# A convolution, window attention and expert block: xn ahead of the low weights, matmul-made pad columns, another order of stacks, scores and weighing, and the upsampled part kept in PSUM

**Trace summary.** How to read it: one execution, slowest core, us unless ns; L and a number is a source line. 1 busy time by engine, 2 the same in 40 slices (tenths; PEclk the granted TensorE clock), 3 DMA queues, 4 the chain that set the end, 5 groups by cost and what they waited for, 6 DMA issues and landing times.

```text
span 48.2 us, 834 instructions; the slowest of 8 cores (44.1 to 48.2 us)
## 1 busy us (share of the span) xinstructions
PE 42.8 (89%) x281; PEld 31.2 (65%) x281; DVE 26.2 (54%) x101; ACT 19.8 (41%) x48; POOL 15.5 (32%) x33
## 2 busy tenths in 40 slices
PE   3999958999999999997993998899999999999800
PEld 1333248996857788775641445897389999999700
DVE  2815276765809640948008332988672068997510
ACT  0074515323272275766650213890347645454000
POOL 5902245400079999994000000004501910000000
PEclk9999999655555556999999999999999999999999
DMA  0195979999200000000000000000000000000011
GB/s 0 36 153 89 223 173 337 273 255 359 87 0 0 0 0 0 0 14 0 7 0 0 0 0 0 0 0 0 0 0 14 0 0 0 0 0 0 0 41 41
DMA packets 1731, 2.53 MB, mean 53 GB/s; under 512 B 496, under 2 KB 1488, under 8 KB 1728
## 3 DMA queue, kind: packets, MB, share of 16 engines
q1 hardware_dynamic: 1456, 2.28, 17.9%
q10 hardware_dynamic: 272, 0.21, 3.3%
HBM read 2.39 MB, written 0.10 MB: 52 GB/s over the span
## 4 chain that ended last, share of the span: by engine, by line
PE 74%; DMA 8%; DVE 8%; issue 2%; SPq 1%; ACT 1%; DVEq 0%
PE ps L844 11%; DMA wts<-in_qkv 8%; PE ps L661 5%; PE ps L801 5%; PE ps L701 5%; PE ps L654 5%; PE ps L711 4%; PE ps L832 4%; PE ps L629 4%; PE ps L726 3%; PE ps L717 3%; PE ps L835 3%; PE ps L833 3%; DVE row_max L471 3%; PE ps L663 2%
## 5 line engine op out<-in xcount | busy, mean ns | idle before, releaser
L629 PE MATMUL ps<-const-bfloat16-1.0 128*128 128x512 bf16 x22 | 7.8, 501 | 0.8 <-PEq L958 0.8
L471 DVE TENSOR_REDUCE row_max<-ps 128x4 fp32r<-128x1024 f32 x4 | 4.9, 1224 | 4.1 <-PE ps L701 4.1
L844 PE MATMUL ps<-w_sb,hid 128*128 128x96 f32 x48 | 6.6, 269 | 0.0
L844 PEld LDWEIGHTS ps<-w_sb,hid 128*128 128x128 f32 x48 | 6.1, 191 | 0.0
L388 ACT ACTIVATE hid<-ps 128x256 f32<-128x256 f32 x12 | 4.5, 384 | 3.7 <-PE ps L835 3.7
L629 PEld LDWEIGHTS ps<-const-bfloat16-1.0 128*128 128x128 bf16 x22 | 2.7, 128 | 4.2 <-issue 3.8
L337 ACT ACTIVATE probs<-ps 128x512 f32<-128x512 f32 (+1 forms) x10 | 4.5, 513 | 2.2 <-PE ps L717 2.2
L298 POOL TENSOR_TENSOR rstd<-var_eps,half_power 128x1 f32<-128x1 f32 x2 | 1.2, 608 | 11.0 <-DVE squares L538 10.9
L832 PE MATMUL ps<-t_hi,w_hi 97*128 97x256 f32 x12 | 4.2, 351 | 0.0
L295 POOL TENSOR_TENSOR w_lo<-w_sb,w_hi 97x384 fp32r<-97x384 f32 x4 | 4.0, 1000 | 0.3
L286 POOL TENSOR_SCALAR tap_w<-pw_mid,small_sb 96x97 f32<-96x97 f32 x5 | 2.6, 532 | 4.5 <-DVE pw_mid L466 4.5
(11 more groups left out here) (154 smaller groups left out, 81.5 us busy)
## 6 DMA issues: line engine op xcount, KB each, us to landing
w_sb<-in_w SPq DMA_DIRECT2D x1, 672.0 KB, 7.2
w_sb<-in_w SPq DMA_DIRECT2D x1, 576.0 KB, 7.9
upc_sb<-in_upc SPq DMA_DIRECT2D x1, 248.0 KB, 5.3
b_sb<-in_b SPq DMA_DIRECT2D x1, 192.0 KB, 7.9
choose_b<-in_choose SPq DMA_DIRECT2D x1, 112.0 KB, 4.8
small_sb<-in_small ACTq DMA_DIRECT2D x1, 103.7 KB, 3.8
out<-acc SPq DMA_DIRECT2D x2, 48.0 KB, 1.6
cst<-in_consts SPq DMA_DIRECT2D x1, 92.0 KB, 3.6
```

The source lines that it names most:

```text
L471: nc.vector.tensor_reduce(row_max[:, h:h + heads, :].rearrange("p h c -> p (h c)"), some, AX.X, ALU.max).then_inc(a_max, heads)
L629: nc.tensor.matmul(bank(k)[:, 0:blocks * P], ones(P), ones(blocks * P), start=True, stop=True)
L844: ins = nc.tensor.matmul(bank(Y[e][c])[:, C * c:C * c + C], hid[:, n, P * c:P * c + P], w2_sb[:, n, :], start=(j == 0 and (c == 0 or Y[e][ ...
```

**Old kernel.**

| what | value |
|---|---|
| time, median of 3 runs | 50.6 us (50.29 to 51.55) |
| the profiled execution: its own time | 50.0 us |
| the profiled execution: span of the slowest core, core 0 | 48.2 us, granted TensorE clock 0.894 |
| spans of cores 1 to 7 | 44.1 to 45.0 us, granted clock 0.993 to 1.000 |
| busy, core 0: PE, PEld, DVE, ACT, POOL | 42.8, 31.2, 26.2, 19.8, 15.5 us |
| core 0, granted clock from 8.4 to 12.0 us, and from 12.0 to 21.6 us | 0.55 and 0.63 |
| core 1, the same two stretches | 1.00 and 1.00 |
| core 1, stages after the last `weigh` of the second half: up_a product, second `by_token`, upb product, bias products, turning of `fine` | 0.60, 0.34, 0.60, 0.62, 0.23 us |
| core 1, `z_mid` add on VectorE | 0.43 us |
| core 1, end of the last `weigh` | 23.32 us |
| core 0, the 13 dummy matmuls at the start | from 0.78 us for 5.23 us |

**Reference program.**

```python
x = x + conv(_ln_c(x))            # below
t = tokens(x); t = t + moe(_ln_t(t))   # 4 experts, 96 -> 384 -> 96, exact GELU, top 2 of 4

# conv, C = 96, 8 heads of 12, 16 windows of 4 x 4
xc = x.reshape(B, Hc, r, Wc, r, C).mean(axis=(2, 4))      # one mean row per window
q, k, v = xc @ qkv_w.T
attn = einsum('bhqd,bhkd->bhqk', q, k) * scale
_, indices = top_k(attn, 4)                               # the windows each window looks at
xo = softmax(attn) @ v                                    # coarse result
Q, K, V = yf @ qkv_w.T                                    # all 256 tokens
a2 = softmax(Qw @ Kg.T * scale); yo = a2 @ Vg             # Kg, Vg: tokens of the chosen windows
xn = dwconv3x3(upsample4(xo), dwx_w, dwx_b)               # "the upsampled part"
z = 0.5 * xn + 0.5 * yo
z = dwconv3x3(z, dw_w, dw_b)
z = einsum('bchw,oc->bohw', z, pw_w) + pw_b
```

**Patch.**

- Start: 10 dummy matmuls in place of 13; one more behind the pooling of the second chunk. On VectorE `xn` comes ahead of both `w_lo` parts.
- Coarse scores: `kc` gets 8 more columns and a 97th row, and `qbd` a row of ones, so that the matmul itself writes the 8 pad columns beside the scores. `match_replace` and ScalarE's exponential read PSUM; the copy `sc_own` is gone.
- The centring of the pointwise weights leaves VectorE: ScalarE takes the mean by an accumulating copy, GpSimd subtracts. GpSimd also makes `x_mid`.
- TensorE's order: stacks 0, 1, 2, then the scores of pair 0, stack 3, scores of pairs 1 and 2, and then the subtracting pass of pair 0; the products that replicate the coarse result come before the last subtracting pass; all four `weigh` come before both `by_token`.
- The upsampled part stays in its PSUM bank, and the fine part is added to it there by matmuls with the identity in place of the two transposes; ScalarE's copy `up_sb` is gone, and VectorE copies the sum where it added before.

```diff
@@ -53,7 +53,7 @@
-WARM_START, WARM_MAP, WARM_NORM, WARM_NORM_LAST, WARM_ROUND = 13, 1, 5, 2, 1
+WARM_START, WARM_HEAD, WARM_MAP, WARM_NORM, WARM_NORM_LAST, WARM_ROUND = 10, 1, 1, 5, 2, 1
 TAPS_A = P // NWIN
...
@@ -127,10 +127,9 @@
         pooled = sb("pooled", [C, NWIN])
-        qbd = sb("qbd", [C, HEADS, NWIN])
-        kc = sb("kc", [C, NWIN])
+        qbd = sb("qbd", [C + 1, HEADS, NWIN])
+        kc = sb("kc", [C + 1, NWIN + 8])
         vc = sb("vc", [NWIN, C])
-        sc_own = sb("sc_own", [P, NWIN + 8])
         top = sb("top", [P, 8])
...
@@ -188,8 +186,8 @@
         SCORE_A, SCORE_B, PV = (0, 1, 4, 5, 2, 3, 2, 3), (0, 1, 4, 5, 0, 1, 2, 3), (7, 4)
-        VC_AT = TOK
-        ZT, CONV = 3, (0, 1)
+        VC_AT, SC_AT = TOK, 2 * NWIN
+        CONV = (0, 1)
         XT2, GATE, UP = (6, 7), 1, (2, 3, 4, 5)
...
@@ -276,11 +272,16 @@
             nc.gpsimd.tensor_copy(chooser[:, :, :].rearrange("p n m -> p (n m)"), choose_b[:, :]).then_inc(chooser_ready, 1)
+            pool.wait_ge(aggr_done, CHUNKS)
+            for c in range(CHUNKS):
+                nc.gpsimd.tensor_scalar(x_mid[:, c, :], xs[:, c, :], mean_var[:, c, 0:1], None, ALU.subtract).then_inc(x_centred, 1)
             nc.gpsimd.memset(z_mid[:, :, :], 0.0).then_inc(pool_set, 1)
             nc.gpsimd.memset(z_left[:, :, :], 0.0).then_inc(pool_set, 1)
             nc.gpsimd.memset(g_prob[:, :, :], -1.0).then_inc(pool_set, 1)
             pool.wait_ge(small_in, 16)
+            pool.wait_ge(pw_mean_done, 1)
+            nc.gpsimd.tensor_scalar(pw_mid[:, 0:C], pw_sb, pw_mid[:, C:C + 1], None, ALU.subtract).then_inc(pw_centred, 1)
             pool.wait_ge(pw_centred, 1)
...
@@ -317,10 +318,13 @@
             act.wait_ge(kc_psum, 1)
-            nc.scalar.activation(kc[:, :], bank(POOLED)[0:C, NWIN:2 * NWIN], ACT.Copy).then_inc(kc_done, 1)
+            act.wait_ge(coarse_set, 3)
+            nc.scalar.activation(kc[0:C, 0:NWIN], bank(POOLED)[0:C, NWIN:2 * NWIN], ACT.Copy).then_inc(kc_done, 1)
             act.wait_ge(t_parts, 1)
             nc.scalar.activation(t_all[:, :], bank(XT)[0:C, 0:TOK], ACT.Copy).then_inc(t_copied, 1)
+            act.wait_ge(small_in, 16)
+            nc.scalar.activation(pw_part[:, :], pw_sb, ACT.Copy, scale=1.0 / C, accum_out=pw_mid[:, C:C + 1]).then_inc(pw_mean_done, 1)
...
@@ -347,7 +351,7 @@
             act.wait_ge(top_neg_done, 1)
-            nc.scalar.activation(ec[:, :], sc_own[:, 0:NWIN], ACT.Exp, bias=top_neg[:, 0:1], scale=COARSE_SCALE,
+            nc.scalar.activation(ec[:, :], bank(COARSE)[:, SC_AT:SC_AT + NWIN], ACT.Exp, bias=top_neg[:, 0:1], scale=COARSE_SCALE,
                                  accum_out=ec_sum[:, 0:1]).then_inc(ec_done, 1)
...
@@ -361,8 +365,6 @@
             nc.scalar.activation(pv_sb[:, 1, :], bank(PV[1])[:, 0:TOK], ACT.Copy).then_inc(pv_copied, 1)
-            act.wait_ge(up_psum_done, 1)
-            nc.scalar.activation(up_sb[:, :, :].rearrange("c i j -> c (i j)"), bank(COARSE)[0:C, 0:TOK], ACT.Copy).then_inc(up_done, 1)
...
@@ -392,6 +394,10 @@
+            nc.vector.memset(kc[:, :], 0.0).then_inc(coarse_set, 1)
+            nc.vector.memset(qbd[C:C + 1, :, :], 1.0).then_inc(coarse_set, 1)
+            dve.wait_ge(coarse_set, 2)
+            nc.vector.memset(kc[C:C + 1, NWIN:NWIN + 8], PADV).then_inc(coarse_set, 1)
             nc.vector.memset(t2[C:C + 1, :], 1.0).then_inc(dve_set, 1)
...
@@ -410,12 +416,12 @@
-            low_weights(1, 1)
             dve.wait_ge(rstd_done, 1)
             for c in range(CHUNKS):
                 nc.vector.tensor_scalar(xn[:, c, :], xs[:, c, :], mean_var[:, c, 0:1], rstd[:, c:c + 1],
                                         ALU.subtract, ALU.mult).then_inc(xn_done, 1)
+            low_weights(1, 1)
             low_weights(0, 2)
...
@@ -425,23 +431,21 @@
             dve.wait_ge(cst_in, 16)
-            nc.vector.tensor_tensor(qbd[:, :, :], bank(COARSE)[0:C, 0:NWIN].unsqueeze(1).to_broadcast([C, HEADS, NWIN]),
+            nc.vector.tensor_tensor(qbd[0:C, :, :], bank(COARSE)[0:C, 0:NWIN].unsqueeze(1).to_broadcast([C, HEADS, NWIN]),
                                     own_rows.unsqueeze(2).to_broadcast([C, HEADS, NWIN]), ALU.mult).then_inc(qbd_done, 1)
             dve.wait_ge(sc_psum, 1)
-            dve.wait_ge(pool_set, 2)
-            nc.vector.max(top[:, :], bank(COARSE)[:, 2 * NWIN:3 * NWIN]).then_inc(top_done, 1)
-            nc.vector.tensor_copy(sc_own[:, 0:NWIN], bank(COARSE)[:, 2 * NWIN:3 * NWIN]).then_inc(sc_done, 1)
+            dve.wait_ge(pool_set, 1)
+            own = bank(COARSE)[:, SC_AT:SC_AT + NWIN + 8]
+            nc.vector.max(top[:, :], own[:, 0:NWIN]).then_inc(top_done, 1)
             dve.wait_ge(top_done, 1)
             nc.vector.memset(top[:, TOPK:8], PADV).then_inc(top_cut, 1)
             dve.wait_ge(top_cut, 1)
-            dve.wait_ge(sc_done, 1)
-            nc.vector.match_replace(chosen[:, :], top[:, :], sc_own[:, :], TAKEN).then_inc(chosen_done, 1)
+            nc.vector.match_replace(chosen[:, :], top[:, :], own, TAKEN).then_inc(chosen_done, 1)
             dve.wait_ge(chosen_done, 1)
             nc.vector.scalar_tensor_tensor(
                 out=mask[:, :, MASK_ROW:MASK_ROW + NWIN], in0=chosen[:, 0:NWIN].unsqueeze(1).to_broadcast([P, HEADS, NWIN]),
                 scalar=TAKEN, in1=neg_own.unsqueeze(2).to_broadcast([P, HEADS, NWIN]), op0=ALU.is_lt, op1=ALU.mult).then_inc(mask_done, 1)
-            nc.vector.tensor_scalar(top_neg[:, :], top[:, 0:1], -COARSE_SCALE, None, ALU.mult).then_inc(top_neg_done, 1)
...
@@ -451,19 +455,13 @@
             low_parts(1)
+            nc.vector.tensor_scalar(top_neg[:, :], top[:, 0:1], -COARSE_SCALE, None, ALU.mult).then_inc(top_neg_done, 1)
             dve.wait_ge(vc_psum, 1)
             nc.vector.tensor_copy(vc[:, :], bank(VPROJ)[0:NWIN, VC_AT:VC_AT + C]).then_inc(vc_done, 1)
             dve.wait_ge(v_psum, CHUNKS)
-            dve.wait_ge(pool_set, 3)
+            dve.wait_ge(pool_set, 2)
             nc.vector.tensor_copy(v_aug[:, :, :, 0:D], bank(VPROJ)[:, 0:CHUNKS * C].rearrange("p (c h d) -> p c h d", c=CHUNKS, h=HEADS)).then_inc(v_ready, 1)
-
-            dve.wait_ge(small_in, 16)
-            nc.vector.tensor_reduce(pw_sum[:, :], pw_sb, AX.X, ALU.add).then_inc(pw_summed, 1)
-            dve.wait_ge(pw_summed, 1)
-            nc.vector.tensor_scalar(pw_mid[:, C:C + 1], pw_sum[:, :], 1.0 / C, None, ALU.mult).then_inc(pw_mean_done, 1)
-            dve.wait_ge(pw_mean_done, 1)
-            nc.vector.tensor_scalar(pw_mid[:, 0:C], pw_sb, pw_mid[:, C:C + 1], None, ALU.subtract).then_inc(pw_centred, 1)
...
@@ -489,9 +487,6 @@
-            for c in range(CHUNKS):
-                nc.vector.tensor_scalar(x_mid[:, c, :], xs[:, c, :], mean_var[:, c, 0:1], None, ALU.subtract).then_inc(x_centred, 1)
-
             dve.wait_ge(pv_psum, 1)
...
@@ -503,11 +498,9 @@
-            dve.wait_ge(zT_psum, 1)
-            dve.wait_ge(up_done, 1)
-            dve.wait_ge(pool_set, 5)
-            nc.vector.tensor_tensor(z_mid[:, 1:1 + SIDE, :], bank(ZT)[0:C, 0:TOK].rearrange("c (i j) -> c i j", i=SIDE),
-                                    up_sb[:, :, :], ALU.add).then_inc(z_done, 1)
+            dve.wait_ge(z_psum, 1)
+            dve.wait_ge(pool_set, 4)
+            nc.vector.tensor_copy(z_mid[:, 1:1 + SIDE, :], bank(COARSE)[0:C, 0:TOK].rearrange("c (i j) -> c i j", i=SIDE)).then_inc(z_done, 1)
...
@@ -648,6 +641,7 @@
             pool_chunk(1)
+            keep_warm(WARM_HEAD, WARM_FIRST)
...
@@ -673,7 +667,8 @@
             pe.wait_ge(kc_done, 1)
-            nc.tensor.matmul(bank(COARSE)[:, 2 * NWIN:3 * NWIN], qbd[:, :, :].rearrange("c h w -> c (h w)"), kc[:, :],
+            pe.wait_ge(coarse_set, 3)
+            nc.tensor.matmul(bank(COARSE)[:, SC_AT:SC_AT + NWIN + 8], qbd[:, :, :].rearrange("c h w -> c (h w)"), kc[:, :],
                              start=True, stop=True).then_inc(sc_psum, 1)
...
@@ -738,16 +733,16 @@
             stack(1)
+            stack(2)
             scores_a(0)
-            stack(2)
+            stack(3)
             scores_a(1)
-            stack(3)
+            pe.wait_ge(kq_ready, PAIRS)
+            scores_a(2)
             pe.wait_ge(neg_ready, 1)
             pe.wait_ge(a_max, 2)
             scores_b(0)
-            pe.wait_ge(kq_ready, PAIRS)
-            scores_a(2)
             pe.wait_ge(ec_done, 1)
...
@@ -759,11 +754,6 @@
             scores_b(2)
-            pe.wait_ge(a_max, HEADS)
-            scores_b(3)
-            pe.wait_ge(v_ready, 1)
-            weigh(0, 0)
-            weigh(0, 1)
...
@@ -771,23 +761,29 @@
                              start=True, stop=True).then_inc(rep_psum, 1)
+            pe.wait_ge(a_max, HEADS)
+            scores_b(3)
+            pe.wait_ge(v_ready, 1)
+            weigh(0, 0)
+            weigh(0, 1)
             weigh(1, 0)
+            weigh(1, 1)
             by_token(0)
-            weigh(1, 1)
+            by_token(1)
             pe.wait_ge(up_a_done, 2)
```

(33 more changed lines are left out.)

**After the run.** Slower: a run takes 7.7% more time than it did.

The changed kernel takes 54.27 us (54.01 to 54.45, 4 runs) against 51.08 us (50.29 to 51.71, 4 runs) of the kernel before on the same chip: 1.077 times as long, with a 95% interval of 1.065 to 1.089. The kernel before has more than one time of its own, as the clock of some core falls in some of its runs and not in others: in 14 later runs it took 46.1 to 46.3 us seven times, 50.3 to 51.8 us five times and 54.0 to 54.2 us twice, and the four runs beside the changed kernel were all of 50.3 us or more.

The account below looks back on a forecast made before the run. The slowest core sets the time, with TensorE the bound nearly everywhere; 0.3 + 0.3 + 0.9 + 0.3 - 0.2 gives 1.6 us, so 50.6 becomes about 49.0, or about 45.5 without the low clock. Predicted 48.8 us, range 45.0 to 50.4.

Parts of the forecast that it names:

- the strongest way to the other side: At the start: 10 dummies rest TensorE longer, slow stretch sooner, longer or on more cores; 51.7 us; slower by over 2% 0.07.
- the replicating products: Before the first by_token: replication earlier, one of the moves said to remove TensorE's standstill of 0.76 us, 0.9 with a gap.
- The forecast for an unchanged clock: Whole kernel, low clock staying on one core: the terms gain 1.6 us, so 50.6 becomes about 49.0 us.
- xn earlier by 0.3 us: At the start: xn stood behind the first low weights and could go about 0.3 us earlier.
- The wait for the last maxima: TensorE's wait of 0.32 us should go, as the third pair's scores come sooner; counted as 0.3 us.
- The wait of 0.76 us at the first turning: Before the first by_token: TensorE's standstill behind VectorE's work goes; counted as 0.9 us with a gap before it.
- The tail: At the tail: identity matmuls take about 0.2 us more than the transposes they replace.
- The bias products: With a dummy matmul, 0.83 us together, they run while z_mid is copied, against a wait of some 0.5 us; gives 0.3.
- The forecast for a clean start: Whole kernel, if the low clock vanishes, as on core 1: about 45.5 us; chance one in three.

**Why the prediction was wrong.**

**The main cause.** The three dummy matmuls taken from the start cost the time. With 10 of them, begun at 0.78 us, TensorE ended them at 4.5 to 5.2 us and rested until xn and the constants were there; on six of eight cores that rest was 1.0 to 1.3 us, and their granted clock fell to half (1.2 GHz) at 7 to 9 us and stayed there for 13 to 24 us. The kernel before with 10 dummies and nothing else changed took 54.6 us, as much as the changed kernel's 54.3 us. The changed kernel with 13 dummies took 48.2 us. With the two products that replicate the coarse result put back in the changed kernel behind the first two weighings, 10 dummies begun at 0.78 us gave 54.4 us, and the same 10 begun at 1.86 us, with no rest behind them, 45.6 us (on another chip). At first the dummies begin one per 0.43 us on every core, and they go over to one per 0.22 us at a moment that differs from core to core, on some only after the last of them. The Trainium skill, page "TensorE: Matmul & The Clock Gate", section "Part 1: The HAM clock gate", says that the half rate is the default and that activity releases it; the traces agree.

**The step that failed.** The prediction took the new start as a gain of 0.3 us and as a chance of one in three that the low clock vanishes. It named what happened as the strongest way to the other side (10 dummies leave a longer rest, and the slow stretch comes on more cores and lasts longer), but gave a loss of over 2% a chance of 0.07 without a reason, and sized it at 51.7 us. One trace of the kernel before could not give that chance: its core 5 rested 1.76 us behind 13 dummies and kept its clock, and that says nothing of 10. With 10 dummies begun at 0.78 us and at most one more behind the pooling, all 18 traced cores that rested 0.65 us or more fell, and all six with 0.63 us or less did not. The size was off because the prediction added about 1 us to the time of before: core 0 of before spent 10 us at half clock, core 1 of the changed kernel 24 us, and its span is 9.0 us above the same core's with 13 dummies (52.3 against 43.3).

**How far the cause is shown.** That the three dummies make the loss is shown by putting them back in one kernel and taking them out of the other. Next to no rest was never followed by an early fall: over all traces none of the 21 cores that rested 0.13 us or less fell so. What is open is why a longer rest tells on one core and not on another. Behind 13 dummies cores rested up to 1.76 us and kept the clock, and with three more dummies behind the pooling one core fell with a rest of 0.47 us while others kept theirs with 1.0 and 1.7 us.

**What was missed: the replicating products.** The prediction counted their earlier place only as a gain. They need `xo_diag`, which VectorE makes after the last maxima; ahead of the last subtracting pass they hold up everything behind them in TensorE's order. TensorE waited 0.75 us for `xo_diag`, where before it had waited 0.3 us for the maxima. All four cores of the changed kernel that were at full clock when this wait came fell to half behind it, and so did two of eight with 13 dummies; with the products late, one of 27 fell there. Putting them late took the time from 48.2 to 45.5 us with 13 dummies. It could not help with 10 (54.4 us), since the early fall came first.

**What held, and what of it was too large: the rest of the sum.** The forecast for an unchanged clock was a gain of 1.6 us: 0.3 at the start and 1.3 from there to the convolution. The second part is read on cores at full clock, from the first projection to the convolution, as medians. The kernel before takes 18.78 us for it (seven cores). With 13 dummies and the replicating products early, as the change has them, it is 18.29 us (six cores), so 0.5 us less; with the products late 17.83 us (eight cores), 0.95 us less. Term by term:

- xn earlier by 0.3 us: the first product came at 5.5 to 6.4 us instead of 6.1 to 6.9, by medians 0.36 us earlier. The term held, though on seven of eight cores TensorE then waited for the constants' DMA and no longer for xn. It made the rest shorter, not longer: with 10 dummies and xn in its old place the rests were 0.89 to 1.75 us, with xn early 0.42 to 1.33 us.
- The wait for the last maxima (0.3 us) was to go. It did not: with the products late TensorE still waits 0.31 us for `row_max`.
- The wait of 0.76 us at the first turning is gone, as forecast; in its place stands ScalarE's copy of the second half, 0.39 us on the chain.
- The tail: the four identity products take 0.61 us against 0.23 us for the transposes, 0.4 us more where 0.2 was forecast. The bias products and a dummy do cover the copy of `z_mid`, and the convolution follows with no wait. Before, TensorE's idle wait for `z_mid` was 0.30 us behind a dummy matmul, not 0.5 us.

**The forecast for a clean start hit in part by luck.** It was 45.5 us, and the changed order with the products late and either repair of the start gave 45.5 us (13 dummies) and 45.6 us (10 begun later). But the kernel before takes 46.1 to 46.3 us in its runs without a fall, so that the 1.6 us would have given about 44.6; the gain was under 1 us. Nor is 45.5 the prediction's own sum: 50.6 less the 4.1 us between core 0 and core 1, less 1.6, is 44.9. A gain too large and a start too high cancelled. And the change as made did not lead there at all. The rest of the distance from 46.2 us to 50.3 us and more is one core's clock.

**What to carry to other kernels.**

Let the dummy matmuls run right into the first real product, on the slowest core to get its data. If fewer are wanted, begin them later rather than end them earlier: 10 begun 1.1 us later did all that 13 did. Neither their number nor the time they cover is a measure by itself. One core ran 13 of them from 0.78 to 5.14 us, rested 1.53 us and kept its clock; another ran 10 from 0.78 to 5.16 us, rested 1.31 us and fell.

In a kernel whose time is the slowest of eight cores, a rare fall sets the time of many runs: 7 of 112 cores of the kernel before fell, and that set the time of 7 of its 14 runs. So read the granted clock and the first products of every core before any sum. Before a product is moved ahead in TensorE's order, look up when its operand is made: all that stands behind it waits too.

**What the runs showed of the hardware.**

- The same start gives different clocks: the kernel before took 46.1 to 54.2 us over 14 runs. Core 0 of its trace fell with a rest of 0.47 us before the first product, while core 5 rested 1.76 us and did not. Which core falls with 13 dummies, and why the low clock lasted 10 us on one core and 24 us on another that was busy all the while, is not settled by these runs.
- A rest need not be long: 0.65 us at the start preceded a low clock of over 20 us, and 0.75 us in the middle one of 3.4 or 6.8 us.
- The granted clock in the records can't be taken alone. It reads 1.00 during the first dummies, which take 0.43 us each, and, with 10 dummies and the replicating products late, 1.000 for whole cores with spans of 52.3 and 52.5 us, whose first projection takes 0.75 us instead of 0.47 us. The Trainium skill, page "TensorE: Matmul & The Clock Gate", section "Seeing it yourself", warns that the trace's clock events have been seen to be unreliable; the traces agree. The durations of equal products decide.
